# A gated cross-attention layer: input transposes moved behind the scores, and the steps of the second norm moved along on VectorE

**Profile.** The page is one execution under the profiler, slowest core; times in us unless marked ns, Lnnn a source line. Parts: engine busy times, 40 slices in busy tenths (PEclk is TensorE's granted clock), DMA queues, the critical chain, the costliest instruction groups (busy, mean ns, idle before and its releaser), DMA issues.

```text
span 351.7 us, 10907 instructions
## 1 busy us (share of the span) xinstructions
PE 336.1 (96%) x2835; PEld 282.6 (80%) x2835; DVE 286.7 (82%) x1290; ACT 247.5 (70%) x908; POOL 192.4 (55%) x369
## 2 busy tenths in 40 slices
PE   7998999999999999999999999999999998989993
PEld 6767778787977797879787978797888776979992
DVE  4789987798889887888799879888898896886771
ACT  3786766588758875887688768876876675856671
POOL 7155554366636663665376547644765561335653
PEclk9999999999999999999999999999999999999997
DMA  6999302000300030003000300040003924223420
GB/s 207 242 366 280 95 0 95 3 3 1 125 0 0 0 123 0 0 0 123 0 0 0 123 0 0 0 138 0 0 0 152 400 100 135 70 76 100 118 82 13
DMA packets 21562, 27.87 MB, mean 79 GB/s; under 512 B 3649, under 2 KB 16789, under 8 KB 21536
## 3 DMA queue, kind: packets, MB, share of 16 engines
q1 hardware_dynamic: 19776, 23.85, 21.8%
q0 software_dynamic: 1504, 3.16, 2.5%
q10 hardware_dynamic: 256, 0.56, 0.5%
HBM read 19.00 MB, written 9.01 MB: 80 GB/s over the span
## 4 chain that ended last, share of the span: by engine, by line
PE 83%; DVE 6%; issue 3%; ACT 3%; DMA 3%; POOLq 1%; DVEq 0%; POOL 0%; ACTq 0%; SPq 0%
PE ps_kv L1377 20%; PE ps_o L1377 15%; PE ps_t L1507 11%; PE ps_w L1377 10%; PE ps_q L1377 10%; PE ps_s L1377 10%; PE ps_t L1377 6%; DMA out<-tile_out,tile_in 2%; ACT prob L579 1%; DVE prob L875 1%; DMA tile_in<-sorted_rows 1%; DVE prob_T L921 1%; PE ps_s L1627 1%; DVE row_fix L909 1%; PE ps_w L1544 1%
## 5 line engine op out<-in xcount | busy, mean ns | idle before, releaser
L438 POOL TENSOR_SCALAR prob<-prob,row_inv 128x128 f32<-128x128 f32 (+1 forms) x256 | 107.0, 436 | 114.5 <-DVE row_inv L915 113.8
L579 ACT ACTIVATE prob<-prob,neg_max 128x128 f32<-128x128 f32 (+1 forms) x256 | 113.1, 451 | 21.8 <-DVE neg_max L875 21.7
L921 DVE COPY prob_T<-ps_t 128x384 f32<-128x384 f32 x123 | 63.1, 549 | 4.7 <-PE ps_t L1507 3.7
L875 DVE CUSTOM_DVE_ANT_0 prob<-ps_s,mask_now 128x128 f32<-128x128 f32 x206 | 57.4, 336 | 0.4 <-PE ps_s L1377 0.4
L1507 PE MATMUL ps_t<-ident,prob 128*128 128x128 f32 x384 | 54.2, 277 | 0.6 <-DVE prob_T L921 0.5
L1507 PEld LDWEIGHTS ps_t<-ident,prob 128*128 128x128 f32 x384 | 43.3, 141 | 13.2 <-issue 10.3
L1377 PE MATMUL ps_o<-prob_T,v_nat 128*64 128x256 f32 (+1 forms) x512 | 49.8, 333 | 0.6 <-ACT o_T L572 0.6
L579 ACT ACTIVATION_READ_ACCUMULATOR prob<-prob,neg_max 128x1 f32 x256 | 50.3, 196 | 0.0
L1377 PEld LDWEIGHTS ps_o<-prob_T,v_nat 128*64 128x64 f32 x512 | 31.8, 136 | 13.9 <-issue 3.4
L1377 PE MATMUL ps_s<-k_T,q_T 64*128 64x128 f32 (+1 forms) x412 | 41.7, 331 | 1.2 <-DVE neg_max L875 0.9
L522 POOL DMA_INDIRECT out<-tile_out,tile_in x23 | 23.5, 1020 | 29.2 <-DVE tile_out L1325 18.0
(11 more groups left out here) (207 smaller groups left out, 620.1 us busy)
## 6 DMA issues: line engine op xcount, KB each, us to landing
ctx_buf<-in_ctx SPq DMA_DIRECT2D x8, 768.0 KB
sorted_rows<-pad_rows SPq DMA_DIRECT2D x8, 642.5 KB, 4.7
tile_in<-sorted_rows SPq DMA_DIRECT2D x24, 128.5 KB, 2.0
packs<-in_L_ffn_W SPq DMA_DIRECT2D x1, 2048.0 KB
packs<-in_L_ffn_W SPq DMA_DIRECT2D x8, 256.0 KB
nat<-in_ctx SPq DMA_DIRECT2D x8, 128.0 KB, 3.5
nat<-in_x SPq DMA_DIRECT2D x1, 768.0 KB, 6.6
w_in<-in_L_xattn_Wk SPq DMA_DIRECT2D x2, 256.0 KB, 4.3
```

The source lines that it names most:

```text
L438: g.tensor_scalar(prob[:, slot, lo:hi], prob[:, slot, lo:hi], row_inv[:, slot, t:t + 1], 1.0, ALU.mult, ALU.mult).then_inc(prob_ready, 1)
L579: s.activation(prob[:, slot, lo:hi], prob[:, slot, lo:hi], ACT.Exp, bias=neg_max[:, slot, t:t + 1], scale=-1.0, accum_out=row_sum[:, slot, ...
L875: v.tensor_tensor_reduce(out=prob[:, slot, lo:hi], in0=scores, in1=mask_now[:, lo:hi], scale=-SCALE, scalar=FLOOR, op0=ALU.add, op1=ALU.mi ...
L921: v.tensor_copy(prob_T[:, slot % TSLOTS, :], ps_t[slot % 2][:, 0:W3]).then_inc(probT_kept, 1)
```

**Starting point.**

| | before |
|---|---|
| median of three runs (lowest to highest) | 353.91 us (353.47 to 354.03) |
| the profiled execution's own time | 354.11 us |
| its span | 351.7 us |
| PE busy | 336.1 us (96%) |
| PEld busy | 282.6 us (80%) |
| DVE busy | 286.7 us (82%) |
| ACT busy | 247.5 us (70%) |
| POOL busy | 192.4 us (55%) |
| chain that ended last | PE 83%, DVE 6%, issue 3%, ACT 3%, DMA 3% |

**Task.**

```python
def reference(x, ctx_1024, mask, g_xattn, g_ffn, ...):      # x (8, 256, 128), ctx_1024 (8, 1601, 128)
    x = x + jnp.tanh(g_xattn[0]) * xattn(layernorm(x), ctx_1024, ctx_1024, mask, Wq, bq, Wk, bk, Wv, bv, Wo, bo)
    x = x + jnp.tanh(g_ffn[0]) * ffn(layernorm(x), W1, b1, W2, b2, Wr, br)
    return x

def xattn(queries, keys, values, mask, ...):                 # H, DK, DV = 16, 64, 64
    q = (queries @ Wq + bq); k = (keys @ Wk + bk); v = (values @ Wv + bv)       # split in 16 heads
    scores = q @ k.T / sqrt(64), masked, then causal
    return softmax(scores) @ v @ Wo + bo

def ffn(x, W1, b1, W2, b2, Wr, br):                          # E, D, H = 8, 128, 512
    indices = jnp.argmax(softmax(x @ Wr + br), axis=-1)
    out = 0
    for i in range(8):
        xi = x * (indices == i)[..., None]
        out = out + (relu(xi @ W1[i] + b1[i]) @ W2[i] + b2[i])
    return out
```

**Change tried.** It changes the order of work inside the loop over batches 1 to 6, on two engines. TensorE does `input_transposes` at the end of quarter 0, behind the values and the scores, and no longer ahead of them. VectorE does steps 0 and 1 of `second_norm` later in quarter 0, behind the copies of the transposed probabilities and the first sums; quarter 0 then holds steps 0 to 4 and quarter 1 steps 5 to 11. Step 3 of `choose` goes from quarter 2 to quarter 3.

```diff
@@ def loop_batch(b), VectorE
                     if g == 3:
-                        for step in (4, 5):
+                        for step in (3, 4, 5):
                             choose(b - 1, step)
                     short_maxima(j + SUMS)
                     if g == 0:
                         normalise_x(b + 1)
                         for h in range(2):
                             keep_probT(p, h, (2 * j + h) % SLOTS)
-                        second_norm(b - 1, 0)
-                        second_norm(b - 1, 1)
                     for h in range(2):
                         keep_probT(p + 1, h, (2 * j + 2 + h) % SLOTS)
                     keep_q(8 * b + PAIRS - 1 + j, a_pair(g) + 1)
...
                     fix_sums(p + SUMS, 2 * (j + SUMS) % SLOTS)
                     invert_sums(p + SUMS, 2 * (j + SUMS) % SLOTS)
-                    for step in ((2, 3, 4, 5, 6), (7, 8, 9, 10, 11), (), ())[g]:
+                    for step in ((0, 1, 2, 3, 4), (5, 6, 7, 8, 9, 10, 11), (), ())[g]:
                         second_norm(b - 1, step)
                     if g == 2:
-                        for step in range(4):
+                        for step in range(3):
                             choose(b - 1, step)
@@ def loop_batch(b), TensorE
                     project_kv(nb, a + 1)
-                    if g == 0:
-                        input_transposes(b + 1)
                     if g == 3:
                         ranks(b - 1)
...
                     for i in range(2):
                         values(p + i, j + i, p)
                     two_scores(p + 4, (j + 4) % PAIRS, b + (j + 4) // PAIRS, nb, a + 1)
+                    if g == 0:
+                        input_transposes(b + 1)
                 output_projection(b)
```

**After the run.** Change in run time: +1.8%.

| | before | after |
|---|---|---|
| median, 8 runs each (lowest to highest) | 353.87 us (353.47 to 354.23) | 359.88 us (359.42 to 361.24) |
| ratio to before, 95% interval | | 1.0177 (1.0162 to 1.0191) |
| the profiled execution's own time | 354.11 us | 359.29 us |
| span | 351.7 us | 357.4 us |
| PE busy | 336.1 us (96%) | 337.7 us (95%) |

What follows compares the result with a forecast made beforehand. The prediction took TensorE, busy almost without a break, to set the time. Six turns times (0.70 - 0.20) us made 3.0 us slower, so 356.6 us, with a range of 354.6 to 358.0 us.

Steps and rivals of the forecast that it cites:

- Steps 5 and 6 of the second norm, moved into quarter 1, delay the query projection of quarter 2: On VectorE, 0.70 us more ahead of the maximum that projection waits for; it starts about 0.50 us later, net.
- Moving the input transposes behind the scores removes quarter 1's pause and frees 0.20 us per turn: On TensorE, scores end 0.53 us earlier, so the 0.24 us pause before quarter 1's query projection goes; 0.20 us gained per turn.
- the cover: Ahead of quarter 1's query projection, six probability transposes were to cover most of ScalarE's 0.60 us copy of the input transposes.
- Step 3 of the choice, moved from quarter 2 to quarter 3, changes nothing that TensorE waits for: On VectorE, the choice step moved one quarter later was to delay nothing TensorE waits for; no cost was counted.
- The sum: Over the loop's six turns, 0.70 us lost less 0.20 us gained in each: 3.0 us slower, 356.6 us.

**Why the prediction was wrong.**

The forecast was slower, and that was right; but it said 356.6 us, at most 358.0, and the time is 359.88 us. The main cause of the loss is that VectorE's small steps were moved into stretches where TensorE waits for what VectorE does next. Two moves make it: steps 5 and 6 of the second norm, now ahead of the first maximum of quarter 2, and step 3 of the choice, now ahead of the probability copies of quarter 3. With the first put back alone the kernel took 357.06 us and a loop turn 34.95 instead of 35.50 us; with the second put back alone 356.93 us and 35.09 us; with both put back 354.20 us and 34.55 us, where the kernel before has 34.47 us. The forecast had counted the first move and held the second to be free. With the second alone put back, the time of 356.93 us lies inside its range, so this is the step that took the time out of it.

- **Steps 5 and 6 of the second norm, moved into quarter 1, delay the query projection of quarter 2: right.** The prediction took 0.70 us per turn from the steps' length at their old place. From one projection to the next it was 7.58 us before and 8.23 us after, 0.65 us more. Moved alone, in the kernel before, they gave 8.24 us there, a turn 0.77 us longer and 358.55 us in all; the 0.1 us on top, in quarter 1's pause, has no known cause.
- **Moving the input transposes behind the scores removes quarter 1's pause and frees 0.20 us per turn: wrong, the pause stayed.** The prediction saw the pause of 0.24 us ahead of quarter 1's projection, which waits for a maximum, and saw that the projection would now wait for a 0.60 us ScalarE copy too. It held that the six transposes between would cover most of the copy. They nearly do: they take 0.65 us of issue. But the copy starts only 0.20 us after they begin (137.54 and 137.74 us), ends at 138.34 us, and the projection starts at 138.58 us, 0.24 us after the copy's end. The failed term is the cover: the prediction let the hand-overs from TensorE to ScalarE and back cost nothing. Here are the rows after the change:

```profile
137.50 0.43 DVE L875 CUSTOM_DVE_ANT_0 prob<-ps_q,mask_now 128x256 f32<-128x256 f32 x1 [0.42 <-PE ps_q L1375]
137.54 0.82 PE L1505 MATMUL ps_t<-ident,prob 128*128 128x128 f32 x6
137.74 0.60 ACT L553 ACTIVATE in_T<-ps_w 128x512 f32<-128x512 f32 x1 [2.80 <-PE ps_w L1388]
...
138.58 0.67 PE L1375 MATMUL ps_q<-in_T,w_in 128*128 128x256 f32 x2 [0.22 <-ACT in_T L553]
```

  The maximum is in time, as was said; the copy took over its wait. The stretch shrank by 0.08 us only (1.12 to 1.04 us), and other stretches of quarter 0 took 0.05 us of that back. With the copy made in two halves, the stretch was 0.83 us and the turn 0.20 us shorter. With steps 5 and 6 in quarter 1 in both kernels, the move of the transposes and of steps 0 and 1 did shorten the turn by 0.15 us (35.24 to 35.09 us); with steps 5 and 6 in quarter 0 it lengthened it by 0.08 us. That the forecast for this part came near, 356.6 us against 356.93 us without the choice step's move, is in part luck: the pause it counted on removing was replaced by one of 0.22 us, and the steps moved alone cost more than it had them cost.
- **Step 3 of the choice, moved from quarter 2 to quarter 3, changes nothing that TensorE waits for: wrong.** It costs 0.41 us per turn, 2.4 us in all. The prediction did not look at what stands behind it on VectorE: copies that start 0.67 us later, of which TensorE's value products feel 0.41 us. The step's own 0.21 us is the smaller part of that delay. The rest, 0.46 us, is the comparison two operations on, which took 0.63 us instead of 0.17 us beside a GpSimd addition of 0.73 us. With that addition left out it took 0.17 us and the turn fell from 35.50 to 35.27 us, about half of the loss, while the moved step, now beside another GpSimd operation, took 0.39 us. By an estimate from these two runs the first 0.26 us of delay cost TensorE nothing, so the step's own 0.21 us would have been free.
- **The sum.** It was 0.70 - 0.20 = 0.50 us per turn, 3.0 us. Measured: 0.65 + 0.41, and -0.03 for all the rest, 1.03 us per turn in turns 3 to 6, and 6.0 us between the medians. The two failed steps are worth 0.41 us and about 0.2 us per turn in this account, and both erred to the low side. The shares are those of the whole change; put back alone, steps 5 and 6 gave 0.55 us, and 0.08 us stayed with the rest.

**What to carry to other kernels.**

Where one engine is busy all the time, judge every small step on another engine by what stands directly behind it in that engine's order: if that is something the busy engine waits for and there is no idle time ahead of it, the step costs about its length (0.65 us for steps of 0.70 us); where the busy engine has some slack, only the delay beyond it counts (0.41 us for one of 0.67 us). When work moves later to remove one wait, add up the whole chain that now hangs on it, with both hand-overs between engines; a second wait of nearly the same length may stand behind the first. Read a step's price at its new place, beside what the other engines do there, not from its length at the old place: step 3 of the choice took 0.42 us at its old place and 0.17 us at the new one, but there the comparison behind it went from 0.17 to 0.63 us.

**What the runs showed of the hardware.**

A VectorE comparison of 16 numbers per partition with two inputs took 0.17 us alone and 0.63 us when it began 0.13 us after a GpSimd addition of 0.73 us; a VectorE multiplication of the same size took 0.17 us over the last 0.13 us of a GpSimd multiplication, 0.39 us when it began 0.25 us after a GpSimd multiplication of 0.61 us, and in the kernel before 0.42 us (149.96 to 150.38 us) beside a GpSimd scaling that ended at 150.36 us. A reduction begun before that addition was not stretched (0.17 us). After the change the query projection of quarter 1 follows 0.24 us after the end of ScalarE's copy that releases it, and in the kernel before, 0.35 us after the end of VectorE's maximum (171.04 to 171.39 us); at quarter 2, whose projection has fewer waits in the program, it is 0.06 us after the maximum's own end (146.75 to 146.81 us). That the number of waits makes this difference was not tried.
